# A graph layer's edge loop: two bf16-splitting subtractions moved from GpSimd to VectorE

## What was changed

The two subtractions of `hid` leave GpSimd's list and stand in VectorE's, with the same operands, waits and semaphores: the first between the scalar messages of tile `four` and the cross sum of tile `two`, the second between the two output products of tile `three`. VectorE's loop now knows stage `zero` as well. All else stays.

```diff
--- before.py
+++ after.py
@@ -522,18 +522,6 @@
                 nc.gpsimd.tensor_tensor(emb_parts[:, a.par, 2, :], emb_rest[:, :], emb_parts[:, a.par, 1, :], ALU.subtract
                                         ).then_inc(emb_c, 1)
 
-            def hid_less_first(a):
-
-                pool.wait_ge(hid_a, a.n(1, 1))
-                wait(pool, hid_c, a.n())
-                nc.gpsimd.tensor_tensor(hid_rest[:, :, :], hid[:, :, :], hid_parts[:, a.par, :, 0:H],
-                                        ALU.subtract).then_inc(hid_rest_done, 1)
-
-            def hid_less_second(a):
-                pool.wait_ge(hid_b, a.n(1, 1))
-                nc.gpsimd.tensor_tensor(hid_parts[:, a.par, :, KH - H:KH], hid_rest[:, :, :],
-                                        hid_parts[:, a.par, :, 3 * H:4 * H], ALU.subtract).then_inc(hid_c, 1)
-
             def gathers(a, side, tiles):
                 p = a.par
                 for t in tiles:
@@ -564,13 +552,11 @@
                         wait(pool, sv_copied, zero.before(2).n(4, 4))
                         pool.sem_inc(gathers_begun, 1)
                         gathers(zero, 0, range(0, G // 2))
-                        hid_less_first(zero)
                     if three_on is not None:
                         emb_less_second(three_on)
                     if zero is not None:
                         pool.sem_inc(gathers_begun, 1)
                         gathers(zero, 0, range(G // 2, G))
-                        hid_less_second(zero)
                         if is_general:
                             pool.sem_inc(gathers_begun, 1)
                             gathers(zero, 1, range(G))
@@ -1265,6 +1251,18 @@
                 dve.wait_ge(rel_kept, 1)
                 nc.vector.tensor_scalar(rel[:, a.par, :], rel[:, a.par, :], -1.0, None, ALU.add).then_inc(rel_done, 1)
 
+            def hid_less_first(a):
+
+                dve.wait_ge(hid_a, a.n(1, 1))
+                wait(dve, hid_c, a.n())
+                nc.vector.tensor_tensor(hid_rest[:, :, :], hid[:, :, :], hid_parts[:, a.par, :, 0:H],
+                                        ALU.subtract).then_inc(hid_rest_done, 1)
+
+            def hid_less_second(a):
+                dve.wait_ge(hid_b, a.n(1, 1))
+                nc.vector.tensor_tensor(hid_parts[:, a.par, :, KH - H:KH], hid_rest[:, :, :],
+                                        hid_parts[:, a.par, :, 3 * H:4 * H], ALU.subtract).then_inc(hid_c, 1)
+
             def destinations_general(a):
 
                 p = a.par
@@ -1298,7 +1296,7 @@
 
             def program(is_general):
                 def body(at, i):
-                    one, two, three, four = (stage(at, by, i) for by in (1, 0, -1, -2))
+                    zero, one, two, three, four = (stage(at, by, i) for by in (2, 1, 0, -1, -2))
                     windows, ring = (NW if is_general else 1), at.par
                     if i == 0:
                         dve.wait_ge(s_length, 1)
@@ -1320,6 +1318,8 @@
                     if four is not None:
                         q_second(four)
                         messages_scalar(four, windows, int(is_general))
+                    if zero is not None:
+                        hid_less_first(zero)
                     if two is not None:
                         cross_sum(two)
                     if four is not None:
@@ -1336,6 +1336,8 @@
                         vt_second(two)
                     if three is not None:
                         out_products_vector(three, ring)
+                    if zero is not None:
+                        hid_less_second(zero)
                     if two is not None:
                         vt_dot_first(two)
                     if three is not None:
```

## The program it belongs to

```python
def _mlp(emb, w1, w2):
    h = jax.nn.relu(emb @ w1 / jnp.sqrt(jnp.float32(w1.shape[0])))   # [E,10] @ [10,16]
    return h @ w2 / jnp.sqrt(jnp.float32(w2.shape[0]))               # [E,16] @ [16,512 or 384]
w = _mlp(emb, fc1_w1, fc1_w2)       # Wss, Wvv, Wsv, Wvs, each [E,16,8]
vdot1 = jnp.einsum('euk,ek->eu', v1, sh1) / SQRT3
s_t = a1 * (jnp.einsum('eu,euw->ew', s1, Wss) + jnp.einsum('eu,euw->ew', vdot1, Wvv))
v_t = a1 * (jnp.einsum('eu,euw->ew', s1, Wsv)[:, :, None] * sh1[:, None, :] + jnp.einsum('euk,euw->ewk', v1, Wvs))
w2 = _mlp(emb, fc2_w1, fc2_w2)      # six blocks, each [E,8,8]
scal, gates, vecs = ...             # the same kind of products of s_t, v_t with w2
edge_out = jnp.concatenate([jnp.tanh(scal), (vecs * jnp.tanh(gates)[:, :, None]).reshape(E, 24)], axis=1)
edge_out = edge_out * norm[:, None]
agg = jax.ops.segment_sum(edge_out, edge_dst, num_segments=num_nodes)
x = _layernorm(x + agg, axis=-1)
```

## Baseline

| | |
|---|---|
| measured, median of 3 runs | 6983.17 us (6982.02 to 6984.89) |
| profiled execution, its own time | 6989.66 us |
| its span in the trace | 6987.8 us |
| busy: VectorE (DVE) | 6455.7 us, 92% |
| busy: TensorE (PE) / weight loads (PEld) | 6295.0 us, 90% / 5890.3 us, 84% |
| busy: GpSimd (POOL) | 4818.4 us, 69% |
| busy: ScalarE (ACT) | 3791.0 us, 54% |
| mean granted clock of TensorE | 0.989 of full speed |

### Its profile

How to read it: one execution, slowest core, us unless ns; L and a number is a source line. 1 busy time by engine, 2 the same in 40 slices (tenths; PEclk the granted TensorE clock), 3 DMA queues, 4 the chain that set the end, 5 groups by cost and what they waited for, 6 DMA issues and landing times.

```text
span 6987.8 us, 228647 instructions
## 1 busy us (share of the span) xinstructions
PE 6295.0 (90%) x74250; PEld 5890.3 (84%) x74250; DVE 6455.7 (92%) x8536; ACT 3791.0 (54%) x9682; POOL 4818.4 (69%) x6059
## 2 busy tenths in 40 slices
PE   0899999999999999999999999999999999999994
PEld 0888888888888888888888888888888888888883
DVE  3999999999999999999999999999999999999994
ACT  1555555555555555555555555555555555555551
POOL 1677777777777777777777777777777777777771
PEclk9999999999999999999999999999999999999996
DMA  4222222222222222222222222222222222222220
GB/s 80 49 50 51 51 51 51 52 49 52 49 52 50 52 50 52 50 52 53 49 51 51 52 49 52 49 52 49 52 50 52 50 52 50 52 50 52 50 52 13
DMA packets 774813, 353.63 MB, mean 51 GB/s; under 512 B 639256, under 2 KB 723192, under 8 KB 774391
## 3 DMA queue, kind: packets, MB, share of 16 engines
q1 hardware_dynamic: 671605, 300.11, 16.7%
q0 software_dynamic: 103168, 53.03, 6.0%
HBM read 298.94 MB, written 4.01 MB: 43 GB/s over the span
## 4 chain that ended last, share of the span: by engine, by line
DVE 38%; issue 34%; PE 16%; DVEq 7%; POOL 3%; SPq 2%; ACT 0%; DMA 0%; POOLq 0%; ACTq 0%
DVE prods L1116 11%; PE p L839 9%; DVE prods L1120 6%; PE pw L834 5%; DVE q L1215 3%; DVEq L1334 3%; DVE msg L1224 2%; DVE vtr L1198 2%; DVEq L323 2%; DVE VT L1192 2%; DVE VT L1186 2%; POOL nodes L540 2%; DVE M L1202 1%; SPq L406 1%; DVE prods L1127 1%
## 5 line engine op out<-in xcount | busy, mean ns | idle before, releaser
L540 POOL DMA_INDIRECT nodes<-in_x,idx x3224 | 3182.3, 987 | 920.0 <-issue 912.4
L839 PE MATMUL p<-identity,prods 128*128 128x128 f32 x29016 | 3530.5, 274 | 15.2 <-issue 14.6
L839 PEld LDWEIGHTS p<-identity,prods 128*128 128x128 f32 x29016 | 3202.0, 142 | 29.1 <-issue 15.9
L834 PE MATMUL pw<-w_stack,hid_t 96*128 96x128 bf16 x22568 | 1741.0, 220 | 239.8 <-DVE prods L1120 175.6
L834 PEld LDWEIGHTS pw<-w_stack,hid_t 96*128 96x128 bf16 x22568 | 1358.0, 98 | 440.5 <-issue 190.5
L1158 DVE TENSOR_TENSOR prods<-pw,M 128x1024 f32<-128x1024 f32 x806 | 970.2, 1204 | 0.0
L503 POOL TENSOR_TENSOR vr<-V,r 128x384 f32<-128x384 f32 x403 | 347.9, 863 | 899.3 <-DVE r L1103 899.3
L1116 DVE TENSOR_TENSOR prods<-pw,V 128x2048 f32<-128x2048 f32 x403 | 915.6, 2272 | 10.9 <-PE pw L834 10.9
L687 ACT ACTIVATE gates_t<-p 128x128 f32<-128x128 f32 x403 | 111.8, 277 | 1406.5 <-PE p L839 1406.5
L660 ACT ACTIVATE hid_t<-pt 96x1024 bf16<-96x1024 bf16 x806 | 816.8, 1013 | 72.0 <-PE pt L822 72.0
L1143 DVE TENSOR_TENSOR prods<-pw,S 128x1024 f32<-128x1024 f32 x403 | 493.5, 1225 | 303.3 <-PE pw L834 235.8
(11 more groups left out here) (127 smaller groups left out, 8396.2 us busy)
## 6 DMA issues: line engine op xcount, KB each, us to landing
dstb<-in_dst SPq DMA_DIRECT2D x403, 504.0 KB
nodes<-in_x,idx POOLq DMA_INDIRECT x3224
emb_stack<-emb_parts SPq DMA_DIRECT2D x2418, 20.0 KB
emb<-in_emb_t SPq DMA_DIRECT2D x403, 40.0 KB
idx<-in_src SPq DMA_DIRECT2D x403, 4.0 KB, 1.6
xw<-x SPq DMA_DIRECT2D x403, 7.9 KB
vecs<-in_vec SPq DMA_DIRECT2D x403, 12.0 KB
late_dst<-in_dst SPq DMA_DIRECT2D x403, 4.0 KB
```

The costliest lines, as they stand in the source:

```text
L540: nc.gpsimd.indirect_dma_start(nodes[:, p, t, side, :], None, x, bass.IndirectOffsetOnAxis(ap=idx[:, p, side, t:t + 1], axis=0)).then_inc( ...
L834: mm = nc.tensor.matmul(pw[:, slot, t, :], hid_t[:, layer, a.par, t, :], w2_stack[:, lo:lo + W], start=True, stop=True)
L839: return nc.tensor.matmul(out, column, identity[:, :], start=first, stop=last, is_transpose=True)
```

## Measured

Change in run time: +0.96%.

The changed kernel takes 7050.67 us (7048.53 to 7053.59) beside 6984.03 us of the kernel before on the same chip: a ratio of 1.0096, 95% interval 1.0083 to 1.0109, so 67 us slower.

The account below looks back on a forecast made before the run. VectorE was taken to bound the loop of 403 tiles: 0.66 us added, 0.48 given back, 0.10 kept for remaining contention, net 0.28 us per tile or 113 us. Forecast 7098 us, slower by 1.6%, range 7045 to 7190.

Parts of the forecast that it names:

- its 0.79 us wait for TensorE: VectorE's idle time before the dot products, once per tile; released by a chain starting on VectorE, so it can't absorb the subtractions.
- Each new operation costs 0.33 us of the tile: Each 256-element subtraction on VectorE: about 0.42 us long, some 0.09 overlapping the next; 0.66 us per tile for both.
- 0.48 us per tile is given back: On VectorE, the second q step (0.25 us) and scalar messages (0.23 us) shorten to undisturbed times without GpSimd's subtractions beside them.
- 0.10 us for the embedding subtraction: GpSimd's embedding subtraction starts earlier, at about 3009.65, and still touches VectorE's q step; 0.10 us per tile kept for that.
- ScalarE's second piece: Second bf16 piece on ScalarE starts about 0.6 us later, behind the late first subtraction, and holds up the copies for TensorE.
- TensorE's slack of 0.41 us: TensorE's wait for the end of VectorE's second vector product before the fill; with added VectorE time should absorb ScalarE's delay.
- The sum of 0.28 us per tile: Net over the loop: 0.66 - 0.48 + 0.10 = 0.28 us per tile, times 403 = 113 us.
- The way to the other side: New VectorE operations cost only 0.25 us each, all 0.48 us returns: level or slightly faster, about 6970 us; chance faster 0.06.

## Afterwards

### Why the change made the kernel slower, and what the prediction had right and wrong

The change moved two subtractions of 128 x 256 elements from GpSimd to VectorE, and the kernel went from 6984.03 to 7050.67 us. **The main cause: VectorE sets the time of each of the 403 tiles, and each subtraction on it lengthens a tile by 0.33 us.** With the second one alone moved, the ordinary tile grew by exactly that, from 16.491 to 16.821 us, and the kernel took 7130.88 us. That the whole change costs only 67 us, and not 403 x 0.67 = 270 us, has two reasons, both from taking the first subtraction away from GpSimd:

1. 164 us of VectorE's busy time came back, because GpSimd's subtraction no longer runs beside VectorE's small operations. The q step went from 591 to 374 ns, the scalar messages from 491 to 328. With an equal subtraction that nobody needs put back on GpSimd they were at 598 and 490 ns again and the kernel took 7211.29 us, 161 us more.
2. 39 us came back from 28 long tiles. GpSimd pauses for 2.2 us ahead of every 112th gather, that is in every 14th tile; before the change this delayed its subtraction, then ScalarE's rounding of the rest, then TensorE, then VectorE, which waited 0.7 to 2.4 us. After it the pauses are still there, but nobody waits behind them. With ScalarE made to wait for the useless subtraction all 28 waits of VectorE were back, and the kernel took 62 us more. It was more than 39 us because TensorE's granted clock was down behind the wait in 25 of the tiles (0.50 to 0.63, and 3.0 to 3.6 us for matmuls that else take 1.92), and before the change in 7.

270 - 164 - 39 = 67 us; the spans differ by 61.7 us. That is no exact account, as busy times of operations that overlap are not distances. From tile to tile the trace has 0.248 us x 402 = 100 us more, less the 39 us of the long tiles: 61 us.

Point by point:

- *VectorE bounds the loop, and its 0.79 us wait for TensorE can't take up the new work.* Right. The wait is 0.79 us after the change too.
- *Each new operation costs 0.33 us of the tile.* Right: 0.41 us long, 0.34 and 0.33 us from start to start. It was worked out from two undisturbed operations of 128 and 192 elements near the end of the trace.
- *0.48 us per tile is given back where GpSimd and VectorE hold each other up, less 0.10 us for the embedding subtraction that moves up.* Right in kind and close in size: 0.38 us was forecast, 164 / 403 = 0.41 us was measured. The parts were not as forecast, and their errors cancel, which is luck. The q step gave back 0.22 us and not 0.15: the embedding subtraction does touch it (in the tile at 3003 us it ends at 3003.36, and the q step starts at 3003.22), but costs it only some 0.03 us, 376 ns beside it and 349 in the 29 tiles where it isn't there. The scalar messages gave back 0.16 us and not 0.23: they take 328 ns and not the 0.28 us of the end of the trace, and what holds them up by 0.05 us was not tried. The vector messages gave back 0.03 us, which was not in the forecast: in the long tiles GpSimd's subtractions ran beside them (0.96 us instead of 0.41).
- *ScalarE's second piece comes about 0.6 us later, and TensorE's slack of 0.41 us absorbs it.* Right in the outcome, with the wrong slack. The piece starts 0.58 us later (2.13 us behind the dot products' start instead of 1.55) and TensorE waits 0.89 us for `vs_t`, the copy behind it, instead of 0.31. But the 0.41 us was TensorE's wait for VectorE's second vector product, in another place, and it is still there (0.47 us). What took the delay up was the slack between the fill for the vector output products and VectorE's start on them, 0.91 us before and 0.44 after (medians). VectorE had no idle time at all before these products (0.0 us, 31.4 before). With only the first subtraction on VectorE, which keeps this delay, the kernel took 6975.54 us, no slower than before.
- *The sum of 0.28 us per tile over all 403 tiles, 113 us, for a time of 7098 us.* Too high by 47 us (the sum itself, 6983.17 + 113, gives 7096). For an ordinary tile it was good: 0.248 us measured. The step that failed is that all tiles were taken to be alike. The forecast was read from one ordinary tile near 3010 us and a few near the end, and the 28 long tiles, 39 us, were not in it; the rest of the difference is 0.03 us per tile. They stood in the profile of before as 31.4 us of VectorE's idle time before the vector output products (L1168), in 28 waits.
- *The way to the other side: the new operations cost only 0.25 us each and all 0.48 us come back.* Neither came: 0.33 us each, and 0.41 us back.

The Trainium skill, "SBUF — State Buffer", section "Who interferes with whom", says that a VectorE instruction with two SBUF inputs contends with a GpSimd instruction that reads SBUF, and that one with at most one SBUF input (outside the faster modes) does not. The traces agree: beside GpSimd's 0.68 us subtraction the q step (two SBUF inputs) took 0.60 us, and 0.35 in those tiles of the same kernel in which a pause of GpSimd put the subtraction behind it; and the vector output products, which read one input from PSUM, took 1.74 us beside GpSimd's second subtraction before the change and 1.75 us without it after the change.

### What to carry to other kernels

Work moved from a half-idle engine to the one that sets the loop costs its full start-to-start time there; set against it what the old place cost the bounding engine, which shows as durations longer than the same instruction has in a stretch where the other engine is quiet. Move only the operation that causes such a hold-up: here the first subtraction alone cost nothing (6975.54 us; the kernel before took 6982.34 beside it), the second alone cost 149 us. And read the distribution of tile times, not one tile: an operation in the list of an engine that now and then pauses passes the pause on to all who wait for it.

### What the runs showed of the hardware beyond that

- GpSimd's list of indirect gathers (3224, of 128 rows each) had 28 pauses of 2.2 us ahead of a gather, where 0.3 us is usual. They came every 112 gathers, ahead of the second gather of every 14th tile, and at the same gathers in all six kernels, whatever stood between the gathers and though the mean tile took from 16.56 to 17.29 us: they go by the number of gathers (or tiles) and not by time. What makes them was not tried.
- A wait of TensorE of 2.2 us could cost more than itself. In 7 of the 28 long tiles of the kernel before, the 16 matmuls behind it took 2.6 to 3.6 us at a granted clock of 0.52 to 0.72; in the other 21 they took 1.92 us at 1.00, after a wait just as long. With a wait of 2.40 us, in the kernel where ScalarE waits for the useless subtraction, they were slow in 25 of 28 tiles. A wait of 0.89 us, in every tile after the change, left the matmuls at 1.92 us.
